# Causal attention on eight cores: scores over all rows, projections as row halves, and new turns with the linear attention

## The chip, the cores and the metric

The kernel runs on all 8 cores of one Trainium2 chip. Each core takes 16 of the 128 images and runs the same program, and no core talks to another. The time is that of the slowest core, in microseconds (us) on the device. An execution's time is 1.75 us longer than the slowest core's span, from its first to its last instruction.

## The reference, cut to what matters

One transformer block over patches of images. It has three parts, and each adds its result to h: a patch tokenizer, a linear attention over each image's tokens, and a decoder layer of causal attention with routed experts. The change touches the causal attention and the order in which it starts beside the linear attention's end.

```python
def reference(x, ...):
    h = _L0_tok_ref(x, ...)                                # [128, 256, 64]
    h = h + _L0_attn_ref(_layernorm(h, axis=-1), ...)      # linear attention
    h = h + _L0_ffn_ref(_layernorm(h, axis=-1), ...)
    return h

def _L0_ffn_ref(x, ln1_w, ln2_w, wq, wk, wv, wo, router_w, w1, w2, w3):
    # 4 query heads of 16, 2 key and value heads, each used by 2 query heads
    h = _rmsnorm(x, ln1_w)
    q, k, v = h @ wq.T, h @ wk.T, h @ wv.T                 # split into heads
    q = q * cos + _rotate_half(q) * sin
    k = k * cos + _rotate_half(k) * sin
    scores = jnp.einsum('bhtd,bhsd->bhts', q, k) / jnp.sqrt(jnp.float32(HD))
    scores = jnp.where(causal[None, None], scores, jnp.float32(-1e+30))
    att = jax.nn.softmax(scores, axis=-1)
    y = jnp.einsum('bhts,bhsd->bhtd', att, v)              # heads joined again
    x = x + y @ wo.T
    flat = _rmsnorm(x, ln2_w).reshape(-1, Cx)
    # router: softmax over 8 experts, the best 2 kept, weights made to sum to 1
    out = sum over e of weights[:, e] * ((silu(flat @ w1[e].T) * (flat @ w3[e].T)) @ w2[e].T)
    return x + out
```

## The kernel before, in words

**Stages.** The kernel is built of stages named by a letter, which is also the start of their tiles' names: a is the tokenizer, b the linear attention, c the causal attention with the router, d the experts. A core's 16 images are handled as 4 groups t of 4 images; a tile [128, 512] holds a group's h with 64 channels for each of 8 blocks of 128 tokens. All is float32 but for the mask.

**Turns.** Each stage has a generator for each engine. A schedule (`second_schedule`, L2290) is a list of letters, and `take_turns` runs the named stage's generator up to its next yield, on every engine in the same order. So it fixes the order of instructions in each engine's queue, by hand. A group of b takes 3 turns and its work is spread over three of its steps: projections at t, squares and scaling at t + 1, products and output at t + 2. A step of c has 12 turns n, and starts at t = -2, since its first parts (statistics of group t + 2, projections of group t + 1) run ahead. SP has no schedule: it runs c's transfers, then d's.

**A step of c.** In turn n of step t, `scores` makes the scores of one head: n // 4 is the part (part 0: four images' diagonal-first blocks, four matmuls of 128 columns; parts 1 and 2: two of 256 columns), n % 4 the head. Each starts with a bfloat16 matmul that writes the mask into the bank (L1469). Before, a head's query and key sit on 32 rows of the tiles c_qc and c_kr, and the matmuls (L1475, L1480) use those 32 rows only. A float32 matmul shows in the trace as two instructions, so four are "x8". DVE then takes the row maxima (`maxima`, L1676), ACT the exponents with their sums (`exponents`, L1383), DVE the sums' reciprocals, POOL divides (`divide`, L1286), and three turns later PE transposes the result (`transpose_probs`, L1494). Three banks pS hold scores. `values` (L1516) multiplies with v at n = 8 and at n = 1 and 4 of the next step, `use_wo` (L1568) is the output projection.

**The projections.** In step t the group t + 1 is projected, in this order: POOL makes c_u (`centre` L1302, `normalise` L1308) and c_ur (`rms_normalise` L1314), PE transposes it (`use_ut`, L1522), DVE copies it to c_urt (L1736), PE makes v (`use_v`, L1544) and six products with w_img (`project`, L1549). w_img holds the weights of the upper and the lower 64 rows apart, with zeros in the other half, so every product uses all 128 rows for one half of the images. Two banks are used, pA and pB: v goes to pA and ACT copies it out (`copy_v`, L1401); of the query q0 goes to pB at n = 3 and q1 to pA at n = 4, then the key's k and ks (for the rotation's cosine and sine) one by one at n = 6 to 9. DVE multiplies each with a table (`with_table`, L1710) and adds (`rotate_key`, L1731).

**Ahead of c.** DVE scales the weights (L1628), clears w_img (L1631) and fills it (L1635); ACT casts the identity and mask; PE's program waits for both before anything that stands behind c's first turn.

**The experts** (L2076, L2077): two matmuls of 64 rows on opposite halves of the rows and 512 columns each make a hidden unit; L2095 multiplies down.

Of the kernel before, what the change touches and what calls it, by code (L numbers as in the profile page):

```python
# [16 lines left out]
ALU = mybir.AluOpType  # L17
# [1167 lines left out]
def causal_attention_phase(nc, ctx, sem, banks, wpack, cpack, H2, before, flat_loaded):  # L1185
# [15 lines left out]
    w_img = sb("w_img", [128, 2, 3 * 128])  # L1201
# [8 lines left out]
    U0 = sb("u0", [128, 512])  # L1210
# [3 lines left out]
    VT = [sb(f"vt{k}", [128, 4, 4, 32]) for k in range(2)]  # L1214
    QC = [[sb(f"qc{k}_{i}", [128, 512]) for i in range(2)] for k in range(2)]
# [13 lines left out]
    RES = [sb(f"res{k}", [128, 512]) for k in range(GROUPS)]  # L1229
# [13 lines left out]
    names = ("consts_loaded prep_act prep_dve prep_pool "  # L1243
# [7 lines left out]
    S = {n: sem("c_" + n) for n in names}  # L1251

# [15 lines left out]
    def sync(sp):  # L1268
        sp.dma_start(wsb[:], wpack).then_inc(S["consts_loaded"], 16)
        sp.dma_start(csb[:], cpack[:, 0:C_C["mask"]]).then_inc(S["consts_loaded"], 16)  # L1270
        for k, half in enumerate(mask_raw):
            sp.dma_start(half[:], cpack[:, C_C["mask"] + 512 * k:C_C["mask"] + 512 * (k + 1)]).then_inc(S["consts_loaded"], 16)


    def gpsimd(pool):
        nc.gpsimd.memset(eps_ln[:], LN_EPS).then_inc(S["prep_pool"], 1)
        nc.gpsimd.memset(eps_rms[:], RMS_EPS).then_inc(S["prep_pool"], 1)
        for k in range(2):
            nc.gpsimd.memset(VT[k][:], 0.0).then_inc(S["prep_pool"], 1)

# [17 lines left out]
        def centre(t, u):  # L1298
            pool.wait_ge(before["h2_ready"], t + 1)
            pool.wait_ge(S["nm_ready"], t + 1)  # L1300
            wait(pool, "u_ready", t)
            nc.gpsimd.tensor_tensor(tiles(U0[:]), tiles(H2[u][:]), each(NM[:]), ALU.subtract).then_inc(S["u0_ready"], 1)  # L1302

        def normalise(t, u):
            pool.wait_ge(S["u0_ready"], t + 1)
            pool.wait_ge(S["rs_ready"], t + 1)
            wait(pool, "x1_ready", t - 3)
            nc.gpsimd.tensor_tensor(tiles(U[u][:]), tiles(U0[:]), each(RS[:]), ALU.mult).then_inc(S["u_ready"], 1)  # L1308

# [16 lines left out]
        def step(t, u):  # L1326
            for n in range(12):
# [22 lines left out]
    def scalar(act):  # L1350
        act.wait_ge(S["consts_loaded"], 64)
        nc.scalar.activation(ident_b[:], c("ident", 128), ACT.Copy).then_inc(S["prep_act"], 1)
        for k, half in enumerate(mask_raw):
            nc.scalar.activation(mask_b[:, k], half[:], ACT.Copy).then_inc(S["prep_act"], 1)
        act.wait_ge(S["prep_pool"], 4)
# [42 lines left out]
        def copy_v(t, u):  # L1398
            act.wait_ge(S["v_mm"], t + 1)
            wait(act, "pv_mm", 3 * (t - 1))  # L1400
            nc.scalar.activation(VT[u % 2][:, :, :, 0:16], pA[:, 0:256].rearrange("p (q g f) -> p q g f", q=4, g=4),  # L1401
# [20 lines left out]
        def step(t, u):  # L1422
            for n in range(12):
# [16 lines left out]
                if n == 4 and has(t + 2):  # L1440
                    squares(t + 2, (u + 2) % 4)
                if n == 4 and has(t - 2):
# [9 lines left out]
    def tensor(pe):  # L1452
        pe.wait_ge(S["consts_loaded"], 64)
        pe.wait_ge(S["prep_act"], 3)
        pe.wait_ge(S["prep_dve"], 7)

        def scores(t, u, n):

            part, head = divmod(n, 4)
            if t == 0 and n == 0:  # L1460
                pe.wait_ge(before["ht_ready"], GROUPS)
# [3 lines left out]
            if n == 0:  # L1465
                pe.wait_ge(S["qc_ready"], 2 * t + 2)
# [3 lines left out]
            r = slice(32 * head, 32 * head + 32)  # L1470
            q, k = QC[u % 2], KR[u % 2]
            if part == 0:
                for m in range(4):
                    o = 256 * (m // 2)
                    last = nc.tensor.matmul(pS[n % 3][:, 128 * m:128 * m + 128], q[m % 2][r, o:o + 128], k[m % 2][r, o:o + 128],  # L1475
                                            start=False, stop=(m == 3))
            else:
                o = 256 * (part - 1)
                for i in range(2):
                    last = nc.tensor.matmul(pS[n % 3][:, 256 * i:256 * i + 256], q[i][r, o + 128:o + 256], k[i][r, o:o + 256],  # L1480
# [16 lines left out]
        def values(t, u, part):  # L1497
# [9 lines left out]
            for b in range(4):  # L1507
# [6 lines left out]
                for head in range(4):  # L1514
                    moving = PTS[(4 * (u % 2) + 4 * part + head) % 8][:, 128 * b:128 * b + 128]
                    last = nc.tensor.matmul(pYT[32 * head:32 * head + 32, o:o + 128], VT[u % 2][:, 2 * j + kb, 2 * i + head // 2, :],  # L1516
# [22 lines left out]
        def use_v(t):  # L1539
            pe.wait_ge(S["urt_ready"], t + 1)  # L1540
            wait(pe, "kc_ready", 2 * t)
# [5 lines left out]
        def project(dst, i, which, done):  # L1547
# [878 lines left out]
```

## Time and profile before

| | us |
|---|---|
| median of 3 runs | 584.54 |
| lowest, highest | 583.46, 585.76 |
| profiled execution, its own time | 588.55 |
| its slowest core's span (core 5) | 586.8 |
| its fastest core's span (cores 1 and 2) | 571.7 |
| PE busy on core 5 | 501.1 (85%) |
| DVE, ACT, POOL busy on core 5 | 383.5, 316.9, 271.4 |

How to read it: each engine (PE is TensorE, PEld its weight loads, DVE VectorE, ACT ScalarE, POOL GpSimd, SP the queue that issues the transfers) runs its own queue in order. "Busy" counts time in instructions. PEclk is the clock granted to TensorE: 1.00 is 2.4 GHz, 0.50 is 1.2 GHz, and a value between is a mixture over the stretch. Behind a timeline row, [1.45 <-ACT c_pts L1391] says that the engine idled 1.45 us before it and what ended the wait. Starts are in us from the core's own first instruction.

### The profile page before, as it was taken

How to read it: one execution, taken by the hardware profiler on the slowest of the kernel's cores; microseconds unless marked ns; L12 is line 12 of the kernel's file. 1: busy time of each engine (PE TensorE's matmuls, PEld its weight loads, DVE VectorE, ACT ScalarE, POOL GpSimd, SP SyncE). 2: the span in 40 equal slices, each digit the busy share in tenths (PEclk: the TensorE clock that was granted, in tenths of full speed). 3: DMA queues.
4: the chain of work that ended last, by engine and by line, in shares of the span. 5: the costliest groups of instructions: out<-in, count | busy, mean ns of one | idle time of the engine just before them, and what ended most of it. 6: DMA issues, size and time to landing. Idle time of an engine off the chain costs nothing. (4 is left out here: it accounts for less than half of the span.)

```text
span 586.8 us, 11253 instructions; the slowest of 8 cores (571.7 to 586.8 us)
## 1 busy us (share of the span) xinstructions
PE 501.1 (85%) x4076; PEld 286.5 (49%) x4076; DVE 383.5 (65%) x735; ACT 316.9 (54%) x704; POOL 271.4 (46%) x250
## 2 busy tenths in 40 slices
PE   1797988988889768459899899999985979999997
PEld 0343554455444336354656666757661434444443
DVE  2644988988999685946358367586655585454543
ACT  3775767867754526421446448568574534444442
POOL 0056567567222134651224327364646275655551
PEclk9999999999999885856589689999975999999999
DMA  8960033120000002000200001005900327675510
GB/s 230 340 232 2 1 145 145 25 123 1 3 1 3 0 2 88 0 2 1 75 0 1 2 0 23 16 1 107 171 4 0 64 56 159 137 158 134 107 34 20
DMA packets 17175, 38.29 MB, mean 65 GB/s; under 512 B 6624, under 2 KB 6880, under 8 KB 16096
## 3 DMA queue, kind: packets, MB, share of 16 engines
q1 hardware_dynamic: 17120, 37.57, 24.6%
q8 instruction: 33, 0.54, 0.4%
q14 instruction: 22, 0.18, 0.1%
HBM read 34.29 MB, written 1.18 MB: 60 GB/s over the span
## 5 line engine op out<-in xcount | busy, mean ns | idle before, releaser
L2076 PE MATMUL bank<-h,d_wsb 64*128 64x512 f32 x176 | 89.7, 636 | 12.3 <-DVE d_hidden L2134 9.4
L2033 ACT ACTIVATE d_silu<-bank 128x512 f32<-128x512 f32 x88 | 52.5, 598 | 78.9 <-PE bank L2077 70.2
L1286 POOL TENSOR_TENSOR c_pr<-c_pr,c_rsum 128x512 f32<-128x512 f32 x48 | 50.3, 1049 | 76.0 <-DVE c_rsum L1683 75.7
L1383 ACT ACTIVATE c_pr<-bank,c_mx 128x128 f32<-128x128 f32 (+1 forms) x128 | 52.6, 425 | 53.6 <-DVE c_mx L1676 53.6
L2077 PE MATMUL bank<-d_gate_slots,d_wsb 64*128 64x512 f32 x128 | 67.0, 646 | 0.0
L2134 DVE TENSOR_TENSOR d_more_hidden<-d_silu,bank 128x512 f32<-128x512 f32 x56 | 38.3, 686 | 34.9 <-ACT d_silu L2033 34.5
L1676 DVE TENSOR_REDUCE c_mx<-bank 128x2 f32<-128x512 f32 (+1 forms) x48 | 32.6, 683 | 39.5 <-PE bank L1480 25.7
L630 DVE TENSOR_TENSOR a_prod<-bank,a_q 128x512 f32<-128x512 f32 x64 | 43.7, 685 | 15.5 <-PE bank L534 15.0
L2076 PEld LDWEIGHTS bank<-h,d_wsb 64*128 64x128 f32 x176 | 30.1, 191 | 46.3 <-DVE d_hidden L2134 18.9
L388 ACT ACTIVATE a_wbc<-bank 128x512 f32<-128x512 f32 x64 | 34.6, 593 | 31.2 <-PE bank L556 31.2
L638 DVE TENSOR_TENSOR a_vw<-bank,a_wbc 128x512 f32<-128x512 f32 x64 | 43.3, 677 | 5.8 <-PE bank L538 2.9
L2012 POOL TENSOR_TENSOR d_gate_slots<-h,d_gate_slots 128x512 f32<-128x512 f32 x32 | 40.9, 1289 | 10.1 <-DMA d_gate_slots<-gate_lines 10.1
L556 PE MATMUL bank<-a_wt,a_csb 64*64 64x512 f32 x256 | 43.2, 611 | 0.0
L646 DVE TENSOR_REDUCE a_ag<-a_vw 128x32 f32<-128x512 f32 x64 | 43.1, 675 | 0.0
L2003 POOL TENSOR_TENSOR d_more_hidden<-d_more_hidden,d_gate_slots 128x512 f32<-128x512 f32 x18 | 22.7, 1272 | 41.3 <-DVE d_more_hidden L2134 41.3
L2134 DVE TENSOR_TENSOR d_hidden<-d_silu,bank 128x512 f32<-128x512 f32 x32 | 21.9, 686 | 28.3 <-ACT d_silu L2033 28.3
L1480 PE MATMUL bank<-c_kr,c_qc 32*128 32x256 f32 x128 | 38.2, 419 | 0.0
L1494 PE MATMUL bank<-c_csb,c_pr 128*128 128x128 f32 x192 | 34.2, 305 | 2.8 <-ACT c_pts L1391 1.5
L534 PE MATMUL bank<-a_x,a_w_key 64*64 64x256 f32 x256 | 32.2, 379 | 2.7 <-DVE a_vw L638 2.7
L538 PE MATMUL bank<-a_x,a_w_value 64*64 64x256 f32 x256 | 33.1, 385 | 1.4 <-DVE a_vw L638 1.4
L538 PE MATMUL bank<-a_early,a_w_value 64*64 64x256 f32 x256 | 32.6, 382 | 0.0
L490 PE MATMUL bank<-a_early,a_csb 128*32 128x256 f32 x384 | 23.4, 387 | 10.2 <-ACT a_wbc L388 9.9
(247 smaller groups left out, 1183.2 us busy)
## 6 DMA issues: line engine op xcount, KB each, us to landing
a_x<-in_x SPq DMA_DIRECT2D x4, 2048.0 KB, 13.2
d_gate_slots<-gate_lines SPq DMA_DIRECT2D x16, 512.0 KB, 8.7
a_early<-in_x SPq DMA_DIRECT2D x3, 2048.0 KB, 28.6
d_gate_slots<-gate_lines SPq DMA_DIRECT2D x16, 252.0 KB
a_early<-in_x SPq DMA_DIRECT2D x4, 512.0 KB, 9.8
h<-c_ft SPq DMA_DIRECT2D x16, 128.0 KB, 2.4
d_gate_slots<-gate_lines SPq DMA_DIRECT2D x8, 168.0 KB
d_wsb<-in_wd SPq DMA_DIRECT2D x1, 1056.0 KB, 5.0
```

Source lines behind the costliest of these rows:

```text
L538: last_v = nc.tensor.matmul(pV[j % 2][out_rows, o], w_value[rows, out_rows], patch_row(X[tv % BUFFERS][rows], 2 * g + r), start=True, stop ...
L556: last = nc.tensor.matmul(dst[out_rows, :], csb[rows, a:a + 64], WT[t % 2][rows, :], start=True, stop=True)
L630: nc.vector.tensor_tensor(by_patch(products_of(CHUNKS * t + p)), by_patch(pK[p % 2][:]), over_pixels(Q[t % 2][:, 32 * p:32 * p + 32]), ALU ...
L638: nc.vector.tensor_tensor(VW[j % 2][:], pV[j % 2][:], WBC[j % 4][:], ALU.mult).then_inc(S["vw_ready"], 1)
L646: nc.vector.tensor_reduce(AG[t % 2][:, 32 * g:32 * g + 32], by_patch(VW[j % 2][:]), AX.X, ALU.add).then_inc(S["ag_ready"], 1)
L1286: nc.gpsimd.tensor_tensor(p, p, each(RSUM[n % 4][:, 0:segments], 512 // segments), ALU.mult).then_inc(S["probs_ready"], 1)
L1383: last = nc.scalar.activation(PR[n % 4][:, o], pS[n % 3][:, o], ACT.Exp, bias=MX[n % 3][:, b:b + 1], accum_out=SUM[n % 4][:, b:b + 1])
L2012: nc.gpsimd.tensor_tensor(gates, F2[u][:], gates, ALU.mult).then_inc(S["xg_ready"], 1)
L2033: nc.scalar.activation(SG[k][:], pH1[own(t, n)][:], ACT.Silu).then_inc(S["silu_ready"], 1)
L2076: nc.tensor.matmul(pH1[own(t, n)][:], wsb[gate_rows, cols], F2[u][gate_rows, :], start=True, stop=True)
L2077: last = nc.tensor.matmul(pH3[third(t, n)][:], wsb[up_rows, cols], gated[up_rows, :], start=True, stop=True)
L2134: nc.vector.tensor_tensor(HG[(UNITS * t + n) % RING][:], SG[g % 2][:], pH3[third(t, n)][:], ALU.mult).then_inc(S["hh_ready"], 1)
```

## The change

1. **Scores of all rows.** The query goes to one tile c_qc for both halves of the group. SP then copies each head's 32 rows into a tile of its own, QH[h] (c_qh), whose other 96 rows POOL set to zero. The score matmuls use 128 rows of QH[h] and of the key. The copy of head h waits until the last scores of the group before have used QH[h] (turn 8 + h). Four copies of 128 KB a group, 16 in all, issued by SP, whose stages now take turns too.
2. **Projections as row halves.** w_img goes away. A query or key projection is two matmuls on opposite 64 rows, one after the other, into pB and pA; three pairs a group at n = 3, 7 and 9 take the place of six products. The pair for the query waits for ACT's copy of v. DVE's table products move to n = 7 (kc0), 8 (kc1), 9 and 10.
3. **Preparation.** The weights are scaled on ACT, at turn n = 5 of step -2, where ACT also makes identity and mask; PE waits for it only at v and at the first scores.
4. **Turns.** `second_schedule` starts c after 3 turns of b, and b's last steps stand between c's turns of steps -2, -1 and 0. The number of turns is the same.
5. **Buffers.** c_vt has 3 buffers, not 2. U0 goes away (`centre` writes U), res is kept in H2's tiles.

```diff
@@ scores
-            r = slice(32 * head, 32 * head + 32)
-            q, k = QC[u % 2], KR[u % 2]
+            if part == 0:
+                pe.wait_ge(heads_loaded[head], 16 * (t + 1))
+            q, k = QH[head], KR[u % 2]
...
-                    last = nc.tensor.matmul(pS[n % 3][:, 128 * m:128 * m + 128], q[m % 2][r, o:o + 128], k[m % 2][r, o:o + 128],
+                    last = nc.tensor.matmul(pS[n % 3][:, 128 * m:128 * m + 128], q[:, m % 2, o:o + 128], k[m % 2][:, o:o + 128],
@@ sync
+        sp.wait_ge(S["heads_cleared"], 4)
+        for t in range(GROUPS):
+            sp.wait_ge(S["qc_ready"], 2 * t + 2)
+            for h in range(4):
+                wait(sp, "scores_ready", 12 * (t - 1) + (9 + h))
+                r = slice(32 * h, 32 * h + 32)
+                sp.dma_start(QH[h][r], QC[r]).then_inc(heads_loaded[h], 16)
+            yield
@@ gpsimd
+        def clear_heads():
+            for h in range(4):
+                nc.gpsimd.memset(QH[h][:], 0.0).then_inc(S["heads_cleared"], 1)
...
+                if n == 3 and t == -1:
+                    clear_heads()
@@ scalar
-            wait(act, "pv_mm", 3 * (t - 1))
+            wait(act, "pv_mm", 3 * (t - 2))
@@ tensor
-        def project(dst, i, which, done):
-
-            nc.tensor.matmul(dst[:], w_img[:, i, 128 * which:128 * which + 128], URT[:], start=True, stop=True).then_inc(S[done], 1)
+        def project(which, done):
+
+            for dst, r in ((pB, slice(0, 64)), (pA, slice(64, 128))):
+                last = nc.tensor.matmul(dst[:], w_in[r, 128 * which:128 * which + 128], URT[r, :], start=True, stop=True)
+            last.then_inc(S[done], 2)
...
+        def use_q(t):
             pe.wait_ge(S["vt_ready"], t + 1)
-            project(pA, 1, 0, "q_mm")
+            project(0, "q_mm")
...
+        def use_k(t):
             pe.wait_ge(S["qc_ready"], 2 * t + 2)
             wait(pe, "x1_ready", t - 1)
+            project(1, "k_mm")
+
+        def use_ks(t):
+            pe.wait_ge(S["kc_ready"], 2 * t + 2)
+            project(2, "k_mm")
...
-                for m, use in ((3, use_v), (3, use_q0), (4, use_q1), (6, use_k0), (7, use_ks0), (8, use_k1), (9, use_ks1)):
+                for m, use in ((3, use_v), (3, use_q), (7, use_k), (9, use_ks)):
@@ second_schedule
-    parts = ["b"] * 3 * (4 - EARLY_GROUPS) + ["c"]
-    parts += ["c"] * c_slots + ["b"] * 3 + ["c"] * c_slots + ["b"] * 3
-    parts += ["c"] * c_slots + ["d"] + ["c"] * (3 * c_slots - 6 + 9) + ["d"] * d_units
+    parts = ["b"] * 3 + ["c"] + ["b"] * 2 + ["c"] * 5 + ["b"]
+    parts += ["c"] * 9 + ["b"] * 2 + ["c"] * 3 + ["b"] + ["c"] * 4 + ["b"] * 2 + ["c"] * 3
+    parts += ["c", "b"] + ["c"] * (c_slots - 1) + ["d"] + ["c"] * (3 * c_slots - 6 + 9) + ["d"] * d_units
@@ build
-            c.sync(sp)
-            d.sync(sp)
+            take_turns(["c", "d", "c", "c", "d", "c", "d"], c=c.sync(sp), d=d.sync(sp))
```

**The order on PE, from the linear attention's group 2 output to the first scores.** Names in b: L1025 to L1037 are `products`, L1045 `fold_output`, L1052 `outputs`. Before:

```order
L1045 MATMUL bank<-bw_w_out,b_kvd 128x64 x2
L1052 MATMUL bank<-b_mx,b_qt 128x128 x4
L1522 MATMUL bank<-c_csb,c_ur 128x128 x4
L1544 MATMUL bank<-c_w_in,c_urt 128x64 x4
L1549 MATMUL bank<-c_urt,c_w_img 128x512 x6
L1025 MATMUL bank<-bw_csb,b_q2n 128x128 x4
L1032 MATMUL bank<-b_k2n,b_qkv 128x128 x4
L1037 MATMUL bank<-bw_csb,b_k2s 128x1 x4
L1045 MATMUL bank<-bw_w_out,b_kvd 128x64 x2
L1052 MATMUL bank<-b_mx,b_qt 128x128 x4
L1469 MATMUL bank<-c_mask_b,c_ident_b 128x512
L1475 MATMUL bank<-c_kr_0,c_qc_0 128x128
```

Now (L1540 is `use_ut`, L1564 `use_v`, L1570 `project`, L1486 the mask, L1493 the scores):

```order
L1540 MATMUL bank<-c_csb,c_ur 128x128 x4
L1564 MATMUL bank<-c_w_in,c_urt 128x64 x4
L1570 MATMUL bank<-c_urt,c_w_in 128x512 x2
L1045 MATMUL bank<-bw_w_out,b_kvd 128x64 x2
L1052 MATMUL bank<-b_mx,b_qt 128x128 x4
L1570 MATMUL bank<-c_urt,c_w_in 128x512 x2
L1025 MATMUL bank<-bw_csb,b_q2n 128x128 x4
L1032 MATMUL bank<-b_k2n,b_qkv 128x128 x4
L1037 MATMUL bank<-bw_csb,b_k2s 128x1 x4
L1570 MATMUL bank<-c_urt,c_w_in 128x512 x2
L1486 MATMUL bank<-c_mask_b,c_ident_b 128x512
L1493 MATMUL bank<-c_kr_0,c_qh 128x128
```

The transposes of c_ur now come ahead of b's output for group 2, b's products of group 3 stand between the pairs k and ks, and group 3's L1045 and L1052 follow the first score.

**The order on POOL at the same place.** h_1 and h_2 are the linear attention's results of groups 1 and 2. Before:

```order
L892 TENSOR_TENSOR h_1<-b_o,b_voh 128x512
L1276 MEMSET c_eps_ln 128x1
L1277 MEMSET c_eps_rms 128x1
L1279 MEMSET c_vt 128x512 x2
L1302 TENSOR_TENSOR c_u<-h_0,c_nm 128x512
L1308 TENSOR_TENSOR c_u<-c_u,c_rs 128x512
L877 TENSOR_TENSOR b_q2n<-b_q,b_f 128x512
L878 TENSOR_TENSOR b_k2n<-b_k,b_f 128x512
L880 TENSOR_TENSOR b_voh<-b_qkv,b_ht 128x512
L892 TENSOR_TENSOR h_2<-b_o,b_voh 128x512
L1314 TENSOR_TENSOR c_ur<-c_u,c_rr 128x512
```

Now:

```order
L892 TENSOR_TENSOR h_1<-b_o,b_voh 128x512
L1314 TENSOR_TENSOR c_u<-h_0,c_nm 128x512
L1319 TENSOR_TENSOR c_u<-c_u,c_rs 128x512
L1325 TENSOR_TENSOR c_ur<-c_u,c_rr 128x512
L877 TENSOR_TENSOR b_q2n<-b_q,b_f 128x512
L878 TENSOR_TENSOR b_k2n<-b_k,b_f 128x512
L880 TENSOR_TENSOR b_voh<-b_qkv,b_ht 128x512
L1291 MEMSET c_qh 128x1024 x4
L892 TENSOR_TENSOR h_2<-b_o,b_voh 128x512
```

c_ur of group 0 moved ahead of b's three operations for group 3, and the four memsets came in ahead of h_2.

**The order on PE around v and q, step 0.** Before:

```order
L1544 MATMUL bank<-c_w_in,c_urt 128x64 x4
L1549 MATMUL bank<-c_urt,c_w_img 128x512
L1469 MATMUL bank<-c_mask_b,c_ident_b 128x512
L1480 MATMUL bank<-c_kr_0,c_qc_0 128x256
L1480 MATMUL bank<-c_kr_1,c_qc_1 128x256
L1494 MATMUL bank<-c_csb,c_pr 128x128 x4
L1549 MATMUL bank<-c_urt,c_w_img 128x512
```

Now:

```order
L1564 MATMUL bank<-c_w_in,c_urt 128x64 x4
L1570 MATMUL bank<-c_urt,c_w_in 128x512 x2
L1486 MATMUL bank<-c_mask_b,c_ident_b 128x512
L1498 MATMUL bank<-c_kr_0,c_qh 128x256
L1498 MATMUL bank<-c_kr_1,c_qh 128x256
L1512 MATMUL bank<-c_csb,c_pr 128x128 x4
```

Both halves of q now stand right behind v, ahead of the next scores.

## Rows read from the trace of the kernel before

**Rows 1.** The cores: span and mean granted clock.
```profile
core 1: 571.7 us, clock 0.942
...
core 5: 586.8 us, clock 0.909
```

**Rows 2.** Core 1: stretch, length, busy PE, PEld, DVE, ACT, POOL, PEclk, DMA share, GB/s.
```profile
283.00:300.00 17.00, 17.00 (x93) 11.23 (x94) 11.02 (x25) 10.04 (x47) 8.25 (x8) 1.00 0.18 65
300.00:320.00 20.00, 18.55 (x153) 11.95 (x151) 16.11 (x34) 13.40 (x48) 10.44 (x11) 1.00 0.00 1
```

**Rows 3.** The same view and columns for core 5.
```profile
283.00:300.00 17.00, 17.00 (x62) 12.28 (x62) 5.14 (x11) 6.44 (x33) 5.37 (x5) 0.54 0.18 65
```

**Rows 4.** Timeline of core 1, 243 to 283 us: start, length, instruction, idle before.
```profile
243.91 0.69 DVE L1157 TENSOR_TENSOR b_o<-bank,b_rq 128x512 f32<-128x512 f32 x1
...
246.30 0.99 POOL L1279 MEMSET c_vt<- 128x512 f32 x2
...
249.32 0.69 DVE L1641 TENSOR_REDUCE c_s<-h 128x8 f32<-128x512 f32 x1
...
249.50 1.08 PE L1025 MATMUL bank<-bw_csb,b_q2n 128*128 128x128 f32 x4 [6.42 <-issue]
...
252.57 0.21 ACT L1366 ACTIVATE c_rs<-c_rv 128x8 f32<-128x8 f32 x1 [4.63 <-DVE c_rv L1660]
...
261.99 1.04 POOL L1314 TENSOR_TENSOR c_ur<-c_u,c_rr 128x512 f32<-128x512 f32 x1
...
263.08 1.11 PE L1522 MATMUL bank<-c_csb,c_ur 128*128 128x128 f32 x4 [3.12 <-POOL c_ur L1314]
...
266.74 3.70 PE L1549 MATMUL bank<-c_urt,c_w_img 128*128 128x512 f32 x4
...
282.51 0.38 PE L1469 MATMUL bank<-c_mask_b,c_ident_b 128*128 128x512 bf16 x1
```

**Rows 5.** Timeline of core 1, PE, from 277 to 349 us.
```profile
277.40 1.06 PE L1032 MATMUL bank<-b_k2n,b_qkv 128*128 128x128 f32 x8
...
278.30 0.95 PE L1037 MATMUL bank<-bw_csb,b_k2s 128*128 128x1 f32 x8
...
300.01 1.02 PE L1549 MATMUL bank<-c_urt,c_w_img 128*128 128x512 f32 x2
300.87 0.38 PE L1469 MATMUL bank<-c_mask_b,c_ident_b 128*128 128x512 bf16 x1
...
346.46 0.60 PE L1522 MATMUL bank<-c_csb,c_xr 128*128 128x128 f32 x4
346.90 0.38 PE L1469 MATMUL bank<-c_mask_b,c_ident_b 128*128 128x512 bf16 x1
347.21 1.15 PE L1475 MATMUL bank<-c_kr,c_qc 32*128 32x128 f32 x8
348.29 0.65 PE L1494 MATMUL bank<-c_csb,c_pr 128*128 128x128 f32 x4
348.79 0.38 PE L1469 MATMUL bank<-c_mask_b,c_ident_b 128*128 128x512 bf16 x1
```

**Rows 6.** DMA issues of the page: KB each, us to landing.
```profile
h<-c_ft SPq DMA_DIRECT2D x16, 128.0 KB, 2.4
```

**Rows 7.** The chain that ended last, core 1, in the experts.
```profile
472.98 0.62 PE bank L2076
...
474.03 0.43 PE bank L2077 x2
```

**Rows 8.** Timeline of core 1, ACT.
```profile
321.87 0.37 ACT L1383 ACTIVATE c_pr<-bank,c_mx 128x128 f32<-128x128 f32 x1
...
323.16 0.21 ACT L1383 ACTIVATION_READ_ACCUMULATOR c_pr<-bank,c_mx 128x1 f32 x1
325.86 0.38 ACT L1401 ACTIVATE c_vt<-bank 128x256 f32<-128x256 f32 x1 [2.48 <-PE bank L1516]
```

**Rows 9.** The tile c_urt on core 1, weight loads: minimum, median, maximum in ns.
```profile
L1549 PEld LDWEIGHTS bank<-c_urt,c_w_img x48: 186/190/337, 266.6 to 377.1; 128*128 128x128 f32 x48
```

More of the change, by code:

```diff
@@ L1213, in causal_attention_phase @@
     URT = sb("urt", [128, 512])
-    VT = [sb(f"vt{k}", [128, 4, 4, 32]) for k in range(2)]
-    QC = [[sb(f"qc{k}_{i}", [128, 512]) for i in range(2)] for k in range(2)]
+    VT = [sb(f"vt{k}", [128, 4, 4, 32]) for k in range(3)]
+    QC = sb("qc", [128, 2, 512])
+    QH = [sb(f"qh{h}", [128, 2, 512]) for h in range(4)]
     KR = [[sb(f"kr{k}_{i}", [128, 512]) for i in range(2)] for k in range(2)]
@@ L1228, in causal_attention_phase @@
     XR = sb("xr", [128, 512])
-    RES = [sb(f"res{k}", [128, 512]) for k in range(GROUPS)]
+    RES = [h for h in H2]
     FT = [sb(f"ft{k}", [128, 512]) for k in range(2)]
@@ L1251, in causal_attention_phase @@
     S = {n: sem("c_" + n) for n in names}
+    heads_loaded = [sem(f"c_heads_loaded{h}") for h in range(4)]
     def wait(eng, name, value):
@@ L1300, in centre @@
             pool.wait_ge(S["nm_ready"], t + 1)
-            wait(pool, "u_ready", t)
-            nc.gpsimd.tensor_tensor(tiles(U0[:]), tiles(H2[u][:]), each(NM[:]), ALU.subtract).then_inc(S["u0_ready"], 1)
+            wait(pool, "x1_ready", t - 3)
+            nc.gpsimd.tensor_tensor(tiles(U[u][:]), tiles(H2[u][:]), each(NM[:]), ALU.subtract).then_inc(S["u0_ready"], 1)
         def normalise(t, u):
@@ L1350, in scalar, with prepare @@
     def scalar(act):
[L1351 to L1355, printed above, removed]
+        def prepare():
+            act.wait_ge(S["consts_loaded"], 64)
+            for a, b in ((384, 448), (0, 128), (128, 256), (256, 384)):
+                nc.scalar.activation(w_in[:, a:b], wsb[:, C_W["w_in"] + a:C_W["w_in"] + b], ACT.Copy,
+                                     scale=w("ln1_w", 1)).then_inc(S["prep_act"], 1)
+            nc.scalar.activation(ident_b[:], c("ident", 128), ACT.Copy).then_inc(S["prep_act"], 1)
+            for k, half in enumerate(mask_raw):
+                nc.scalar.activation(mask_b[:, k], half[:], ACT.Copy).then_inc(S["prep_act"], 1)
+            act.wait_ge(S["prep_pool"], 5)
         def squares(t, u):
@@ L1439, in step @@
                     copy_probs(t, u, n - 3)
-                if n == 4 and has(t + 2):
+                if n == (2 if t == -1 else 4) and has(t + 2):
                     squares(t + 2, (u + 2) % 4)
+                if n == 5 and t == -2:
+                    prepare()
                 if n == 4 and has(t - 2):
@@ L1515, in values @@
                     moving = PTS[(4 * (u % 2) + 4 * part + head) % 8][:, 128 * b:128 * b + 128]
-                    last = nc.tensor.matmul(pYT[32 * head:32 * head + 32, o:o + 128], VT[u % 2][:, 2 * j + kb, 2 * i + head // 2, :],
+                    last = nc.tensor.matmul(pYT[32 * head:32 * head + 32, o:o + 128], VT[t % 3][:, 2 * j + kb, 2 * i + head // 2, :],
                                             moving, start=first, stop=final)
@@ L1539, in use_v @@
         def use_v(t):
+            if t == 0:
+                pe.wait_ge(S["prep_act"], 4)
             pe.wait_ge(S["urt_ready"], t + 1)
-            wait(pe, "kc_ready", 2 * t)
+            wait(pe, "ks_ready", 2 * t)
             wait(pe, "rl_ready", t - 2)
@@ L1979, in sync @@
         load(0, 0)
+        yield
         store_gates(0)
```

67 lines of the change are left out of this document (22 added, 45 removed).

## The prediction

> **What bounds the kernel now.** I read the cores first. The eight cores end between 571.7 and 586.8 us [rows 1], and the late ones are those with the lower mean clock: core 1 has 0.942, core 5 has 0.909. The metric is the slowest core, so the clock of one core counts in full. Next I read one stretch on two cores. From 283 to 300 us, the first scores, core 1 is at 1.00 (2.4 GHz) [rows 2] and core 5 at 0.54, so mostly at the lower level of 1.2 GHz [rows 3]. In those 17 us core 5's PE issues 62 matmuls and core 1's 93. The work is the same, so this stretch alone is 5 to 6 us of core 5's extra 15 (31 of 93 matmuls in 17 us).
>
> Then the timeline of core 1. The stretch from the linear attention to the first causal scores is a chain, not a load [rows 4]. DVE ends the linear attention's second group at 244.60 us and then spends 4.7 us on preparing weights (L1628 to L1635) before it starts on the causal part's first statistics at 249.32. PE stands still for 6.42 us ahead of L1025, because its program waits for that preparation too. The root's input is ready at 252.57, but the tile c_ur, which PE needs, is only made at 261.99, behind three products and an addition of the linear attention on POOL. The first mask matmul, with the scores behind it, starts at 282.51.
>
> From there PE is the bound. In [rows 5] each group of matmuls starts where the last one's share ends, with no idle time in front. A removed PE instruction there comes straight off the end. DVE is the next: 16.1 of 20 us busy between 300 and 320 us [rows 2].
>
> **The start: minus 10 us (6 to 14).** The preparation moves from DVE to ACT, after the squares of the linear attention's group, and without the zeroed copy of the weights (L1631, L1635). So c_s starts at 244.6. From c_s to the root took 3.25 us (249.32 to 252.57), then come a normalise and c_ur of 1.04 us each [rows 4] with a handoff: c_ur is ready at about 250.3, not 263.0. PE's transposes start 12.8 us earlier. From there to the first scores it took 19.4 us (263.08 to 282.51). Now the same chain has the linear attention's groups 2 and 3 between its steps on PE (the first order listing): q, L1045 and L1052, k, L1025 to L1037, ks. Key cosines and sines no longer share the wait, since the ks matmul waits for both cosines. I walk it with eight DVE operations of 0.68 us, PE's L1549 at 3.70 us for four at the low level (half of it at the high one, 0.86 for two [rows 5]): 18 to 22 us. L1045 and L1052 of group 3 now stand behind the first score instead of ahead of it, so that second score still waits for them: from L1032 and L1037 to the mask it is 4 us for all of them (278.30 to 282.51), of which up to 2.5 come back. So 12.8, changed by plus 1 to minus 3, less up to 2.5, hence 10. POOL's four memsets of 128x1024 cost about 1.0 us each by the 0.99 for two of half the size [rows 4]; they stand ahead of h_2 and the head copies but behind c_ur(0), and DVE's o1 for h_2 comes later than they end. They cost nothing while q is later than about 258.6; without that cover, at most 4 us. The head copies of 128 KB land like h<-c_ft, in 2.4 us [rows 6], plus issue: hidden by the key's six DVE operations, 4 us, and its two pairs on PE.
>
> **Scores of all rows: minus 13 us (11.5 to 16.3).** The copies QH hold one head and zeros, so the matmul has 128 rows and the same columns. In [rows 5] eight instructions of 128 columns with 32 rows hold PE from 347.21 to 348.29, 1.08 us. Eight with all rows (L1032) hold it from 277.40 to 278.30, 0.90 us. The four transposes behind a score take 0.50 us (348.29 to 348.79), those behind other transposes 0.44 (346.46 to 346.90). So changing the rows in use costs 0.18 in the scores and 0.06 in the transposes, each step; I take the scores of 256 columns to pay the same. The mask ahead of the scores takes 0.31 us; how much of it is the change of rows no row shows; I bound it by nothing and by 0.10, about half of the 0.18 with which the scores pay for coming and for going. 48 steps by 0.24 to 0.34 is 11.5 to 16.3 us. I take 13. The trace shows the reason: the same columns, with and without a change of rows.
>
> The Trainium skill ("TensorE: Matmul & The Clock Gate", the table under "Why this matters for your kernels") says that a single matmul of 32 rows takes the same time as one of 128. By that rule this term is 0 and the sum 13 us smaller. The instruction alone may agree, the sequence above does not.
>
> **Projections as row halves: minus 5 us (4 to 6).** Six full matmuls of 512 columns (two instructions each, 0.86 us) become three pairs on opposite halves of the rows. The experts' stage shows what such a pair does: L2076 and L2077, two instructions in 0.43 us once under way, four in 0.86, and 0.62 for the first one after another row pattern [rows 7], 0.2 more. So 5.2 us per group becomes 3 x (0.86 + 0.2), at most 3 x 1.26: 1.4 to 2.0 us per group. Three groups lie in the PE-bound part.
>
> **Waits that it adds: plus 4 us and plus 3 us.** Half of the q pair now needs bank pA, so the whole pair waits for ACT's copy of v, which stands behind the exponents of step 3. From the end of scores 3 to that copy's end: the maximum 0.69 (like c_s), exponents 1.5 (321.87 to 323.37), copy 0.38, handoffs 0.3 [rows 4, 8], 2.9 us. PE has 0.50 of transposes and some 0.85 of v in that time, so it stops for about 1.5 us, in three groups: 4 us (0 to 6). Before, q0 went to pB without waiting and a whole step lay ahead of q1. The third V buffer removes ACT's wait of 2.48 us at 325.86 [rows 8], which PE did not feel. The second 3 us is for DVE and ACT becoming late: a step of PE falls from 1.89 to about 1.6 us, ACT's exponents alone take 1.5 [rows 8] with half a copy on top, in four of twelve steps, and DVE has its statistics, additions and rotations in steps 5 to 9. Bounds 0 and 9. The head copies for the next group are issued after steps 8 to 11 and used three steps later, over 4.5 us, against 2.4 to land: nothing. SP's order holds the first gate stores behind group 3's copies, two turns later, while the experts that use them start a whole group of scores further on: nothing.
>
> **The sum.** 10 + 13 + 5 - 4 - 3 = 21 us less for every core: core 1 goes from 571.7 to 550.7. The profiled execution is 588.55 us, 1.75 above its slowest span, and 4.0 above the median of 584.54. In a median execution the slowest core is therefore some 11 us behind core 1. I put those 11 us down to low clock among scores, as in [rows 3]. At 283 us cores fall or stay low where scores of 32 rows follow a thin stretch; on core 1 full-row projections stand ahead, 3.70 us for four at the low level from 266.74 [rows 4], and the scores behind them run at the high one. I expect denser work ahead of the scores and all rows in them to leave about 5 us. 550.7 + 5 + 1.75 = **557 us**; from the profiled time: 588.55 - 21 - 10 = 557.5.
>
> **The rivals.** *The clock keeps its lottery* (0.20): all terms hold, the slowest core still spends two stretches at the low level. 584.5 - 21 = 564 us. For it: nothing in the trace separates rows in use from how dense they come.
>
> *Waits take the place of the scores' gain* (0.17): PE's step falls but DVE, at 80% between 300 and 320 us, and ACT set the pace, or a matmul of 32 rows costs what one of 128 does. Then 10 + 5 - 4 stay: 573 us. Against: ACT is busy 13.4 of those 20 us, and neither engine holds PE there.
>
> *Everything adds* (0.12): 12 + 16 + 5, no new waits, no core behind: 571.7 - 33 + 1.75 is 541 us. For it: ACT's copy of v no longer waits, and the low level may end sooner. Against: q must wait for that copy by the order.
>
> *Slower* (0.03): the weight loads come into the open. They take about 0.19 us per instruction [rows 9], and the scores have 256 instructions. Fully exposed they add 49 us: 584.5 + 49 - 8 = 625. It decides once over 0.043 us of each is exposed (11 us of other gains over 256). Against it: L1032's eight follow each other at 0.11 us, with all rows. The Trainium skill (the same page, "Part 3: Packing small matmuls — row/col tiling") says weight loads overlap running matmuls only when the row group differs; the trace disagrees, by those 0.11 us.
>
> *No change that can be told* (0.01): the gains cancel with waits.
>
> **The numbers.** Forecast 0.47. A measurement of this kernel tells about 0.5% from no change, 3 us. Faster: 0.47 + 0.20 + 0.17 + 0.12, less 0.01 for a bad end of the third, 0.95. Slower 0.03, same 0.02. The range takes in the first three rivals: 541 to 574 us.
>
> **What would show it.** The first mask matmul at about 272 us on a core like core 1, c_ur at 249 to 250. Mask to mask in a bare step of scores 1.6 us, not 1.89. An idle time of PE of 1 to 2 us ahead of the q pair, ended by ACT c_vt. A group period of 30 to 31 us. Cores within 8 us of each other, with no stretch at 0.5 among the scores. I am wrong if the bare step stays at 1.85 or above, if the first scores come after 277 us, or if cores still lie 15 us apart.

## The result and the profile after

The changed kernel takes **570.07 us** (median; 569.4 to 571.12) beside 585.15 us for the kernel before on the same chip: a ratio of 0.9733, 95% interval [0.968, 0.9787], faster. Run again on another chip it took 570.24 us, a ratio of 0.9761 [0.9723, 0.9798]. The forecast was 557 us, with a range of 541 to 574. In some executions a kernel ran several per cent slower on one die; the ratios here leave such runs out.

First the cores of the profiled execution (569.4 us), span and mean granted clock:

```profile
core 0: 567.0 us, clock 0.935
core 1: 565.8 us, clock 0.943
core 2: 567.6 us, clock 0.946
core 3: 563.7 us, clock 0.942
core 4: 566.8 us, clock 0.943
core 5: 565.4 us, clock 0.940
```

They lie within 4 us, where before they lay 15 us apart [rows 1]. That execution of the kernel before is a wide one: in the 32 executions of it on which the ratios below rest, the cores lie 8 to 19 us apart, with a median of 10.8. Core 1 gained only 5.9 us, core 5 21.4. The stretch that parted them, 17 us from about the first mask on [rows 2, 3], begins 11 us earlier in the changed kernel. There it reads, on core 5 (columns as there):

```profile
272.00:289.00 17.00, 14.87 (x84) 13.05 (x84) 7.56 (x18) 7.60 (x38) 5.42 (x5) 0.77 0.18 65
```

84 matmuls at 0.77, where it issued 62 at 0.54. So the clock is still low when the scores begin, but the low level ends sooner: on core 5 the first scores take 1.92 us from 271.07 on, and 1.05 from 280.97 on. The start, timeline of core 1 of the changed kernel:

```profile
245.63 0.68 DVE L1644 TENSOR_REDUCE c_s<-h 128x8 f32<-128x512 f32 x1
...
249.27 0.21 ACT L1383 ACTIVATE c_rs<-c_rv 128x8 f32<-128x8 f32 x1 [3.17 <-DVE c_rv L1663]
...
250.74 1.04 POOL L1325 TENSOR_TENSOR c_ur<-c_u,c_rr 128x512 f32<-128x512 f32 x1
...
272.00 0.59 PE L1486 MATMUL bank<-c_mask_b,c_ident_b 128*128 128x512 bf16 x1 [3.53 <-DVE c_kr L1736]
272.38 1.92 PE L1493 MATMUL bank<-c_kr,c_qh 128*128 128x128 f32 x8
```

The first mask stands at 272.00 rather than 282.51 [rows 4]: 10.5 us earlier. But the last of the 48 masks stands at 402.7 rather than 409.4, only 6.7 earlier. From first to last it takes 130.7 us instead of 126.9, although each step has less work. Windows of that stretch on core 1, the kernel before and then the changed one, say why:

```profile
282.50:409.40 126.90, 124.28 (x941) 83.17 (x940) 89.64 (x196) 81.57 (x298) 66.37 (x62) 1.00 0.21 46
```

```profile
272.00:403.00 131.00, 113.46 (x953) 91.37 (x954) 90.14 (x202) 81.83 (x299) 66.14 (x61) 0.96 0.25 54
```

PE is busy 10.8 us less, with more instructions (some of the linear attention's last ones are among them), and idle for 17.5 us instead of 2.6. Its granted clock falls from 1.00 to 0.96. The timeline of PE, core 1, around the end of a group and the q pair of the next shows where:

```profile
333.11 1.13 PE L1570 MATMUL bank<-c_urt,c_w_in 64*128 64x512 f32 x4 [0.35 <-DVE c_kc L1713]
334.17 0.39 PE L1486 MATMUL bank<-c_mask_b,c_ident_b 128*128 128x512 bf16 x1
...
337.28 0.63 PE L1512 MATMUL bank<-c_csb,c_pr 128*128 128x128 f32 x4 [0.34 <-DVE c_pts L1692]
339.61 0.63 PE L1540 MATMUL bank<-c_csb,c_xr 128*128 128x128 f32 x4 [1.71 <-DVE c_ks L1713]
340.58 0.61 PE L1486 MATMUL bank<-c_mask_b,c_ident_b 128*128 128x512 bf16 x1 [0.34 <-DVE c_kr L1736]
340.98 1.91 PE L1493 MATMUL bank<-c_kr,c_qh 128*128 128x128 f32 x8
...
352.98 1.13 PE L1570 MATMUL bank<-c_urt,c_w_in 64*128 64x512 f32 x4 [1.32 <-ACT c_vt L1418]
...
359.98 0.38 PE L1486 MATMUL bank<-c_mask_b,c_ident_b 128*128 128x512 bf16 x1
360.19 1.03 PE L1498 MATMUL bank<-c_kr,c_qh 128*128 128x256 f32 x4
361.06 0.60 PE L1512 MATMUL bank<-c_csb,c_pr 128*128 128x128 f32 x4
361.49 0.38 PE L1486 MATMUL bank<-c_mask_b,c_ident_b 128*128 128x512 bf16 x1
```

Three things are to be seen. The bare step is 1.51 us (359.98 to 361.49), against 1.89 from 346.90 to 348.79 [rows 5]. A pair of projections holds PE for 1.06 us (333.11 to 334.17). And PE now waits in five places, where that part of a group had no idle time of 0.3 us or more before: for ACT's copy of v, and around the group's end for the keys' products. Behind the waits of 1.71 and 0.34 us the eight score matmuls take 1.91 us rather than 1.05 (277.06), so at 1.2 GHz. On core 1 that is one of three such pieces in the stretch; the others begin at 272.0 and 312.8 us, behind waits of 3.53 and 2.28. The wait of 3.01 us at 303.83 was followed by full clock. DVE and ACT, same core, show how the keys come late:

```profile
337.15 0.64 DVE L1679 TENSOR_REDUCE c_mx<-bank 128x2 f32<-128x512 f32 x1
338.69 0.17 DVE L1686 RECIPROCAL c_rsum<-c_sum 128x2 f32<-128x2 f32 x1 [0.90 <-ACT c_pr L1400]
338.77 0.69 DVE L1713 TENSOR_TENSOR c_ks<-bank,c_csb 128x512 f32<-128x512 f32 x1
339.55 0.97 DVE L1736 TENSOR_TENSOR c_kr<-c_kc,c_ks 128x512 f32<-128x512 f32 x1
```

```profile
334.44 1.28 ACT L1383 ACT_TABLE_LOAD   x1
...
336.35 1.28 ACT L1400 ACT_TABLE_LOAD   x1
337.64 0.47 ACT L1400 ACTIVATE c_pr<-bank,c_mx 128x256 f32<-128x256 f32 x1
```

The second sine product stands at n = 10, behind a reciprocal that waits for exponents, which wait for ACT's two table loads of 1.28 us around the square roots. The Trainium skill ("ScalarE: Activation LUTs", "What ACT_TABLE_LOAD costs") gives about 1283 ns for such a load; the trace agrees. The page adds a drain of about 1380 ns to it. Here the exponents start 0.01 us behind the load (336.35 + 1.28 to 337.64), so by the measurement the load alone is paid.

### The profile page after: what moved, and what is told of

Same layout as the page of the kernel before. It is cut to its first block and busy times, and to the rows that moved or that the text cites. A ratio compares the mean times of both kernels' runs of the same rounds, so it can differ in the third digit from the quotient of the medians.

```text
span 567.6 us, 11272 instructions; the slowest of 8 cores (563.7 to 567.6 us)
## 1 busy us (share of the span) xinstructions
PE 465.3 (82%) x4064; PEld 278.6 (49%) x4076; DVE 384.3 (68%) x728; ACT 316.9 (56%) x708; POOL 276.1 (49%) x255
## 5 line engine op out<-in xcount | busy, mean ns | idle before, releaser
L1512 PE MATMUL bank<-c_csb,c_pr 128*128 128x128 f32 x192 | 30.7, 284 | 8.8 <-ACT c_pts L1408 4.3
L1498 PE MATMUL bank<-c_kr,c_qh 128*128 128x256 f32 x128 | 32.8, 379 | 0.5 <-issue 0.2
```

## The experiments

Theory: the changed turns put the keys and v so late that PE waits, and these waits eat the steps' gain; what closed the gap between the cores is the scores of all rows. Rivals: DVE and ACT set the pace by their load; or the turns closed the gap.

**rows32**, scores of 32 rows in the changed kernel, and **rows64**, of 64:

```
-            q, k = QH[head], KR[u % 2]
+            q, k, r = QH[head], KR[u % 2], slice(32 * head, 32 * head + 32)
             ... q[r, ...], k[...][r, ...]       # rows64: slice(64 * (head // 2), 64 * (head // 2) + 64)
```

> The changed kernel with one thing undone: each score matmul reads the 32 rows of its head again (of the same tiles, behind the same copies and waits), not all 128. Theory A (rows in use set the pace of the score matmuls, and they are on the path): the bare step from mask to mask goes from 1.54 back to about 1.88 us; 48 steps make 16 us, of which the waits ahead of each group's first scores (3.0 and 2.3 us in the group that starts at 303.8 us) take back a part, so +6 to +12 us, a ratio of 0.984 to 0.994 to the kernel before. Rival B (DVE and ACT set the pace of the groups whatever PE does): +0 to +3 us, 0.973 to 0.978. Of the lag: if the rows in use made the cores fall apart, their spans are 8 us or more apart again and one core shows a granted clock near 0.5 among its scores; if the order of turns did, they stay within 3 us.

> The changed kernel with the scores over 64 rows: the two heads of a half, one of them zeros in the query copy. Theory K (two separate effects: the longer step is paid at each change of the rows in use, the clock goes with how many rows are in use): the bare step is 1.80 to 1.88 us as with 32 rows, since the rows change as often, but the clock lies between, 0.90 to 0.94, and the time between the changed kernel and rows32, 580 to 605 us, a ratio of 0.995 to 1.035. Rival L (one effect, both go with the rows missing): the bare step is about 1.75 us and the clock near the changed kernel's, 0.985 to 0.995. Rival M (any part of the rows is as bad as a quarter of them): as rows32, 1.05 to 1.065.

rows32: 1.0591 [1.0563, 1.0618], 619.5 us. That is 49 us over the changed kernel and four times the most I had expected. The step is 1.86 us as foreseen, some 17 us in 48 steps; the other 32 go with a lower clock. Core 1 of rows32 from 270 to 300 us (profiled execution, 611.8 us), and the other seven show 0.50 to 0.53 there:

```profile
270.00:300.00 30.00, 28.82 (x96) 19.55 (x94) 11.99 (x29) 10.22 (x46) 7.06 (x7) 0.50 0.11 37
```

rows64: 1.0497 [1.0452, 1.0542], 612.2 us. Two of its cores, and the same 20 us on each:

```profile
core 1: 609.7 us, clock 0.870
core 2: 581.8 us, clock 0.924
```

```profile
360.00:380.00 20.00, 19.53 (x100) 14.35 (x103) 4.87 (x12) 5.69 (x27) 3.12 (x3) 0.50 0.06 14
```

```profile
360.00:380.00 20.00, 18.83 (x142) 13.16 (x140) 11.73 (x25) 10.13 (x43) 7.50 (x7) 1.00 0.07 16
```

Core 1 spends the stretch at 0.50, core 2 at 1.00, with the same program. Which cores fall changes: in six executions core 0 took 607.9, 583.1, 582.6, 603.5, 609.6 and 584.4 us. So the lottery of [rows 1] is back, larger. Core 2 at full clock, timeline of PE, shows the step alone:

```profile
382.62 0.38 PE L1486 MATMUL bank<-c_mask_b,c_ident_b 128*128 128x512 bf16 x1
382.93 1.13 PE L1498 MATMUL bank<-c_kr,c_qh 64*128 64x256 f32 x4
383.99 0.66 PE L1512 MATMUL bank<-c_csb,c_pr 128*128 128x128 f32 x4
```

Mask to scores 0.31, scores 1.06, against 0.21 and 0.87 with all rows: 64 rows cost what 32 do. Theory K holds for the step and in its direction for the clock, but five of the eight clocks lie below its 0.90, and the time (612) is above its 580 to 605 and nearer to rival M. In the trace single score matmuls of 256 columns start 0.216 us apart in both kernels; the first is followed after 0.320 and the last after 0.307 us where rows change. So the Trainium skill's table ("TensorE: Matmul & The Clock Gate", "Why this matters for your kernels") agrees with the single instruction and not with the sequence, which pays 0.35 us per step for coming and going.

**padded**, a longer step with all rows:

```
+            for _ in range(2):
+                nc.tensor.matmul(pS[n % 3][:], ident_b[:], mask_b[:, min(part, 1), :], start=True, stop=True)
             nc.tensor.matmul(pS[n % 3][:], ident_b[:], mask_b[:, min(part, 1), :], start=True, stop=False)
```

> The changed kernel with the mask matmul of each score step issued three times (128 rows, 512 columns, the first two write what the third writes again): PE has 0.42 us more work per step, so the bare step is 1.96 us, longer than the 1.86 us of rows32, but every score matmul still reads all rows. Theory G (scores of 32 rows let the clock fall, not the longer steps): the clock stays at 0.93 or more on all cores; 48 steps of 0.42 us are 20 us, less what the waits of PE give back, so +8 to +16 us, a ratio of 0.986 to 1.001 to the kernel before. Rival H (rows32 lost its 49 us because PE was busy without a pause, and any longer step would do the same): clock 0.87 to 0.90 on several cores, 600 us or more, a ratio above 1.02.

0.9866 [0.9822, 0.991], 577.1 us, cores at 571.7 to 575.3 us with clocks of 0.943 to 0.952. Theory G holds, rival H falls: a bare step is 1.95 us, longer than in rows32, and the clock stays. Between these two the difference lies in the rows of the scores, not in the time that PE is busy. The matmuls that padded adds use all rows themselves, and no run adds them to rows32. padded is also the price of PE's work in the changed kernel: 20.2 us added, 6.1 us (0.0105 of 583) arrive, 6.9 by the medians. That is the net price, since waits and clock change with it. The keys' wait at 305.8 us is 0.76 instead of 3.01 us, and the 20 us that hold the slow scores above stand at 1.00 rather than 0.91, padded and then the changed kernel, core 1:

```profile
340.00:360.00 20.00, 17.90 (x173) 13.91 (x172) 10.81 (x26) 12.17 (x52) 9.72 (x10) 1.00 0.18 40
```

```profile
340.00:360.00 20.00, 18.34 (x178) 15.85 (x176) 10.95 (x26) 12.06 (x52) 9.66 (x9) 0.91 0.13 28
```

The Trainium skill (the same page, "Part 1: The HAM clock gate") says the gate follows how busy PE has been. By that alone core 1 of rows64, busy 19.53 of 20 us, should be the one at full clock; these runs show that the rows of the scores matter too, and the measurement decides. Whether it is their number, or the change from few rows to all and back in every step, they do not separate.

**oldturns**, the list of turns of the kernel before; **fullproj**, projections of 128 rows with `w_img` again; **scores_alone**, both; **rows32_fullproj**, scores of 32 rows and projections of 128:

```
-            for dst, r in ((pB, slice(0, 64)), (pA, slice(64, 128))):
-                last = nc.tensor.matmul(dst[:], w_in[r, 128 * which:128 * which + 128], URT[r, :], ...)
+            for i, dst in enumerate((pB, pA)):
+                last = nc.tensor.matmul(dst[:], w_img[:, i, 128 * which:128 * which + 128], URT[:], ...)
```

> The changed kernel with the list of turns of the kernel before (scores of all rows and row-half projections stay). Theory: the first mask of the causal attention comes at 281 to 283 us of the span on core 1 rather than at 272.0, and all of it reaches the end: +9 to +11 us, a ratio of 0.989 to 0.992 to the kernel before. Rival (the groups wait for DVE's and ACT's late work anyway, so an early start is partly used up by waits in the first group, whose period was 28.5 us before and is 31.8 now): the first group's period falls back to 29 to 30 us and only +6 to +8 us arrives at the end. Of the lag: if the earlier turns closed it, the cores' spans are 8 us or more apart again; if all-row scores did, they stay within 3 us.

> The changed kernel with the projections undone alone: each pair is again two matmuls over 128 rows against weights that are zero in the other image's rows (ACT scales those weights, a memset of POOL more). Theory D (the halves of a pair run side by side: in rows32 they start 7 ns apart and the next matmul 1.05 us after the first, against 0.86 us for each before): each of three pairs per group costs 1.72 us rather than 1.06, 2.0 us per group, 6 to 8 us in all where PE sets the pace; with the waits that take part of it back +3 to +6 us, a ratio of 0.979 to 0.984 to the kernel before. Rival (PE's slack ahead of the keys covers it): within 2 us of the changed kernel, 0.972 to 0.977.

> The change's scores of all rows alone: projections of 128 rows and the turns of the kernel before (the copies, the waits and DVE's later keys stay, since they belong to the scores and the pairs). Theory A: the turns are worth 6 us by the run oldturns and the row halves 3 to 6, so 578 to 582 us, a ratio of 0.990 to 0.997 to the kernel before; cores within 4 us of each other, clock 0.93 to 0.95. Rival (the start and the projections do not matter beside the clock): 570 to 576 us, 0.975 to 0.987.

> Both matmul changes undone, only the new turns, the copies and the waits stay: scores of 32 rows and projections of 128. rows32 was 49 us slower than the changed kernel, where the steps of 1.86 us explain 16; the rest is a granted clock of 0.50 in 270 to 300, 360 to 380 and 400 to 440 us. Theory E (it is scores of 32 rows together with half-row projections that let the clock fall; with projections of 128 rows, as in the kernel before, it falls less): the mean clock is back at 0.91 to 0.94 and the time 575 to 590 us, a ratio of 0.985 to 1.01. Rival F (scores of 32 rows let the clock fall whatever the projections; it is the new turns that bring the stretches closer together): 610 us or more, a ratio of 1.04 to 1.06, clock 0.87 to 0.90.

| kernel | ratio to before | median, us | slowest minus fastest core, profiled execution, us |
|---|---|---|---|
| scores_alone | 0.9939 [0.9892, 0.9987] | 584.2 | 6.3 |
| oldturns | 0.9864 [0.9846, 0.9882] | 575.5 | 3.2 |
| fullproj | 0.9813 [0.9757, 0.987] | 575.3 | 3.6 |
| changed_again | 0.9761 [0.9723, 0.9798] | 570.2 | 3.6 |
| rows32_fullproj | 1.0176 [1.0117, 1.0234] | 596.6 | 12.3 |
| rows32 | 1.0591 [1.0563, 1.0618] | 619.5 | 17.0 |

> The changed kernel itself, beside the two below on the same chip, so that they can be set against it and not only against the kernel before. From the first comparison (0.9733 [0.968, 0.9787]): 0.970 to 0.977. oldturns, fullproj, keys, vcopy and keys_vcopy are to be read against this value.

The turns are worth 6.0 us with row halves (0.9864 less 0.9761), the rival's value. Of the 10 us by which the first mask comes early, the rest is lost by the last, which stands at 408.1 in oldturns after a first mask at 282.1 (126.0 us for the stretch, 130.7 in the changed kernel). The row halves are worth 4.4 us with the old turns (0.9939 less 0.9864). With the new turns it is 3.0 us by the ratios (0.9813 less 0.9761) and 5.0 by the medians, and there the intervals overlap. All-row scores alone, with the waits they bring and with the preparation on ACT, are worth 3.6 us: core 1 takes 576.4 us there, **4.7 more** than before [rows 1], and only the slowest core gains. In oldturns the cores stay together, so it was not the turns that closed the gap; scores_alone, at 6.3 us here and 2.4 to 8.3 in the eight executions behind its ratio, has closed most of the gap. The last two rows of the table say more: with scores of 32 rows, row halves cost 24 us, where with all rows they gain 3. rows32_fullproj met neither expectation: it lies between both, at clocks of 0.901 to 0.929. It has the matmuls of the kernel before, and yet it is 10 us slower than that (0.0176 of 585). So the 6 us of the new turns are shown beside scores of all rows only; beside scores of 32 rows the turns, copies and waits together lose. Scores of 32 rows lower the clock with either form of projection, and with row halves they lower it further.

**keys**, the key path one turn earlier; **vcopy**, the copy of v ahead of the exponents of n = 3; **keys_vcopy**, both; **copyfirst**, keys_vcopy with DVE's copies of the probabilities ahead of the keys:

```
-  PE:  (7, use_k), (9, use_ks)          +  (7, use_k), (9 if t < 0 else 8, use_ks)
-  DVE: key_cos 1 at n == 8, key_sin and rotate_key at n == 9 and n == 10
+  DVE: for t >= 0 key_cos 1 at n == 7, key_sin and rotate_key at n == 8 and n == 9
-  ACT: copy_v at n == 4                 +  copy_v at n == 3 (vcopy)
-  PE:  use_v behind transpose_probs     +  use_v ahead of it (vcopy)
```

> The changed kernel with the key path one turn earlier in the steps that have scores: PE's third pair at n = 8 rather than 9, DVE's second cosine product at n = 7, its sine products and sums at n = 8 and 9 rather than 9 and 10. Theory A (the last half of the new keys is late, and the first scores of the next group and the flat transposes wait for it): the waits of 3.0, 0.34 and 0.34 us for c_kr and of 1.7 and 1.55 us for c_ks go, each of the three group periods (31.8, 36.8, 35.7 us) falls by 2 to 3 us, 6 to 8 us in all: a ratio of 0.959 to 0.964 to the kernel before. Rival B (DVE and ACT carry the group; the wait for keys is only where PE's slack collects): within 1.5 us of the changed kernel, 0.971 to 0.976, with as much new idle time of PE ended by c_pts, c_pr or c_mx elsewhere in the group.

> The changed kernel with the v projection ahead of the transposes of its turn and ACT's copy of v ahead of the exponents of n = 3 rather than of n = 4. Theory A (PE's wait of 1.3, 0.5 and 1.3 us ahead of the q pair is on the path): the three waits go and 2 to 3 us come off, a ratio of 0.967 to 0.970 to the kernel before. Rival B (the time is taken back at the group's end, where PE waits for the keys): PE's waits ahead of the q pair go, those ahead of the next group's first scores grow by as much, and the time stays within 1 us of the changed kernel.

> Both repairs of the changed kernel: keys one turn earlier, and the v copy ahead of the exponents of n = 3. keys alone gave 0.9718 [0.9703, 0.9733] and vcopy alone 0.9692 [0.9675, 0.9709], about 2 and 4 us under the changed kernel. Theory A (each wait hides the other, since PE waits for the keys at the group's end and for c_pts instead when they are early; with both gone the steps close up): the gains add or more, 561 to 564 us, 0.961 to 0.966. Rival B (once the keys are early PE waits for c_pts and c_pr, DVE's and ACT's own pace, and nothing more comes off): 565 to 567 us, 0.968 to 0.972.

> keys_vcopy (0.9619 [0.9574, 0.9664]) with DVE's copy of the transposed probabilities ahead of the key products in n = 7 and 9 rather than behind them. In keys_vcopy PE waits 0.6, 1.0 and 0.6 us for c_pts ahead of the transposes that come before each group's end. Theory I (the wait is one of order within DVE's turn): those waits go and 1 to 2 us come off, 0.958 to 0.961. Rival J (DVE is busy without a pause from 323.6 to 337.8 us, so it is its work that is late and not the order): within 1 us of keys_vcopy, and the keys or the maxima are late by as much.

| kernel | ratio to before | median, us | first to last mask, core 1 |
|---|---|---|---|
| keys | 0.9718 [0.9703, 0.9733] | 567.2 | 128.4 |
| vcopy | 0.9692 [0.9675, 0.9709] | 565.5 | 128.9 |
| keys_vcopy | 0.9619 [0.9574, 0.9664] | 563.8 | 126.3 |
| copyfirst | 0.9647 [0.9614, 0.9679] | 563.7 | 126.5 |

keys gave 2.5 us (0.9761 less 0.9718), not 6 to 8: the waits for c_ks and c_kr went, but others of up to 1.60 us for c_pts and 0.77 for c_pr stand in their place, so this is nearer to rival B. vcopy gave 4.0, more than expected: the waits for c_vt went, and the one for c_pts in the first group fell from 2.28 to 0.63 us. The two add, as theory A had it: 6.4 us by the medians, **8 us by the ratios**, the fastest version here beside copyfirst. What is left at a group's end in keys_vcopy, PE of core 1, and in copyfirst:

```profile
337.93 0.63 PE L1512 MATMUL bank<-c_csb,c_pr 128*128 128x128 f32 x4 [1.01 <-DVE c_pts L1694]
338.41 0.66 PE L1540 MATMUL bank<-c_csb,c_xr 128*128 128x128 f32 x4
339.45 0.38 PE L1486 MATMUL bank<-c_mask_b,c_ident_b 128*128 128x512 bf16 x1 [0.39 <-ACT c_pr L1400]
```

```profile
329.89 1.13 PE L1570 MATMUL bank<-c_urt,c_w_in 64*128 64x512 f32 x4 [0.61 <-DVE c_kc L1715]
...
336.69 0.66 PE L1540 MATMUL bank<-c_csb,c_xr 128*128 128x128 f32 x4 [1.02 <-POOL c_xr L1308]
```

Reordering DVE's turn took the wait for c_pts away and brought ones for c_kc and c_xr: the same time, rival J. So DVE's order between these products is not what sets the time. That it is the load of the group's second half fits (DVE has no pause from 323.6 to 337.8 us in keys_vcopy), but no run took work away there.

## Why the prediction was right or wrong

**The start** was right in size, 10.5 us at the first mask for 10 forecast, with c_ur at 250.74. At the end 6.0 arrive. I had let the linear attention's outputs come back at up to 2.5 us, and they do: L1045 and L1052 hold PE for 2.0 us behind the first score, with a wait of 0.8 between them. The rest I had left whole.

**Scores of all rows:** the bare step was right, 1.51 to 1.55 us for 1.6 forecast, and so was the reason: the price is at the change of rows, 32 or 64 alike. But 48 bare steps at 0.35 us less would be 17 us, and core 1 got 8. From the first mask to the last, masks, scores and transposes held its PE for 86.3 us before and for 78.3 us now, each counted from its start to the next one's start, less the wait between. The three pieces at 1.2 GHz took back some 3.5 us of it, by how long the same instructions take elsewhere in the stretch. Another 2 us go where a wait follows: a set of four transposes holds PE for 0.60 us there and for 0.43 elsewhere. So this term, 13 us, was too large, because I priced a bare step at full clock 48 times.

**Projections** were right: 1.06 us per pair, 6.3 us less of PE in the stretch by the same count for the 4 to 6 forecast. At the end 3.0 to 4.4 us arrive by the ratios.

**Waits** are the step that failed, its second term above all, plus 3 us for DVE and ACT becoming late. PE's idle time rose by 15 us in the stretch of the scores, of which the q pair's (1.30, 0.47 and 1.32) is 3.1, near my first term of 4. The linear attention's wait is another 0.8. The other 11 are outside the bounds of 0 and 9. Of the waits of 0.3 us and more, those for the keys' products (c_kc, c_ks, c_kr) make 7.9 us, where there were none before, and those for probabilities (c_pts, c_pr) 4.8 instead of 2.6. I saw that the ks matmul waits for both cosines and charged it in the start alone. In the groups the same order puts the second sine product and sum one turn later, and behind them stand the next group's first scores and the flat transposes. I had also called DVE the next bound and then let PE's step fall by a fifth.

That PE's work no longer came straight off the end is what padded measures: a third of it arrives. So core 1 gained 5.9 us, not 21, and the group periods were 31.8, 36.8 and 35.7 us, not 30 to 31. The count up to the last mask: 10.5 us of start, 8.0 of steps and 6.3 of projections, less 14.3 of idle time, 2.0 of L1045 and L1052, and 1.7 of v and the flat transposes. That leaves 6.8, and the last mask comes 6.7 us earlier.

**The lag** was forecast to shrink from 11 to 5 us; it is now 2 us by the profiled run (567.6 beside 565.8), so this term was 3 us too small. rows32, rows64, padded and oldturns show that it goes with the rows in the scores, which I had only guessed at, with denser work beside it. The stretches at 0.5 are not gone. They last 3 to 10 us on cores 1, 4 and 5, where core 5 had some 17 us before. Core 4 of the changed kernel, among its first scores:

```profile
272.00:281.00 9.00, 7.44 (x32) 7.27 (x34) 2.88 (x8) 1.50 (x8) 1.27 (x1) 0.50 0.01 2
```

Together: 21 us of terms became 6, and the lag gave 3 more than forecast. The result is 13 us above the point, between the forecast and the rival of the waits (573 us), whose mechanism, in part, it is: DVE and ACT became late, but by order as well as by load, since keys_vcopy won 6 to 8 us back by order alone. That the time lies inside the range is in part luck: two misses of opposite sign met, and the waits are larger than I had allowed for. Of what to look for, the first mask, the bare step, the wait ahead of the q pair and the cores' agreement came, and c_ur nearly (250.74 for 249 to 250). The group period did not, and neither did scores without a stretch at 0.5.

Left open: whether it is the number of rows or the change of rows that goes with the lower clock, and why row halves lower it only beside scores of few rows. No run tried scores of 96 rows or few rows without a change, nor took DVE's four memsets for the experts (2.8 us, from 305.3 us in the changed kernel) out of the first group.

## What to carry to other kernels

When a change shortens the steps of the bounding engine, walk each product that crosses to the next iteration (here keys and v) against the new period before counting the gain; here each of the two, moved one turn earlier, gave 2.5 to 4 us. A step's gain read from a bare, undisturbed step is an upper bound: here half of it was left in the stretch. Adding known work to the bound engine is a cheap measure of how much of a gain will arrive: here a third, with the clock's part in it. And with several cores look at each core's clock per stretch, and compare like stretches: beside the new turns and row halves, scores of all rows were worth 17 us by their duration and 32 by the clock.

## What was not expected of the hardware

- With scores of 32 rows and row-half projections all eight cores ran 270 to 300 us at 0.50 to 0.53, and six of them 360 to 380 us at 0.50, and the kernel took 49 us more for some 17 us of longer steps.
- The low level costs in portions: of the 48 spans that the cores of rows64 had in six executions, 41 lie at 581.8 to 585.6, 591.2 to 597.4 or 607.9 to 611.6 us.
- More work on PE went with a higher clock: padded had 0.943 to 0.952, the changed kernel 0.935 to 0.946. Its waits before the scores are shorter; that these are the reason was not tried by itself.
- The two halves of a pair run side by side: a pair of two 64-row matmuls of 512 columns holds PE for 1.06 us, two of 128 rows for 1.72 (2 x 0.86).
